# Four stages in a row on one core: the next stage opened inside the end of the one before

### What is the reference?

```python
    x = L0_attn_a_x
    x = x + _L0_attn_a_ref(_layernorm(x, axis=-1), ...)   # linear attention, 16 heads, features elu(q @ proj) + 1
    x = x + _L0_ffn_ref(_layernorm(x, axis=-1), ...)      # 8 experts, one is chosen for each token
    x = x + _L0_attn_b_ref(_layernorm(x, axis=-1), ...)   # retention, 8 heads, causal with decay, gated
    x = x + _L0_ffn_ref(_layernorm(x, axis=-1), ...)      # the same experts again
    return x
```

```python
        indices_s = jnp.argmax(gates, axis=1)
        scores = jnp.max(gates, axis=1)
        for e in range(E):
            mask = (indices_s == e).astype(x.dtype)[:, None]
            h = jax.nn.gelu(x @ w1[e] + b1[e], approximate=False)
            out = out + mask * (h @ w2[e] + b2[e])
        out = out * scores[:, None]
```

### Which lines change?

The engine programs of the stages are no longer separate blocks. An expert layer's program is cut into three opening steps (`begin`), which are called inside the last steps of the stage ahead, and the remaining blocks. Retention's opening (the layer norm, the projections and the rotation of its first two batches, and the loading back of the first half of the rows) is cut into pieces that each engine runs after given blocks of the first expert layer (`early(left)`, where `left` counts the blocks to the end). The second expert layer uses other PSUM banks, retention too; retention's working tiles no longer lie in the expert layer's buffers. The expert buffers `xT` and `hT` have 3 places where they had 4, and the ring of finished blocks has 42 places in the first expert layer, 47 in the second. Three semaphores, cut at blocks 20 and 39, count the stores home of the first layer, where there were two, cut at block 39. In the expert layers, logits and choice of the second part run at block 3 (before: at 1 and 2). The row statistics at the end of retention are spread out, so that GpSimd can root one group of eight tiles ahead of the last.

```diff
-XB, WB, YO = 8, 4, 47
+XB, WB, HB = 8, 4, 3
+YO = (42, 47)
...
+        back = dict(rows=xres, cuts=(20, 39), out=[sem(f"rows_out{i}") for i in range(3)], loaded=[sem(f"rows_in{i}") for i in range(3)])
+        final = dict(rows=out.rearrange("p t d -> (p t) d"), cuts=(31,), out=[sem(f"final_out{i}") for i in range(2)])
...
+        experts0 = experts(nc, ap, buf, moe, bulk, route0, back, flow, pool_of, ((0, 1), (2, 3), (4, 5), (6, 7)), const)
+        retain = retention(nc, ap, buf, moe, const, route0, route1, back, flow, sem, bulk, sb)
+        experts1 = experts(nc, ap, buf, moe, bulk, route1, final, flow, pool_of, ((3, 4), (7, 5), (0, 1), (6, 2)))
...
+        @block.vector
+        def _(dve):
+            ahead = retain["vector"](dve)
+            begin, blocks = experts0["vector"](dve, ahead)
+            attention["vector"](dve, begin)
+            blocks()
+            begin, blocks = experts1["vector"](dve)
+            ahead.main(begin)
+            blocks()
...
 # attention, end of the VectorE program
             features(b, U - 1)
+            begin(0)
             normalise(b, 0)
+            begin(1)
             normalise(b, 1)
+            begin(2)
             add(b)
...
 # expert layer, TensorE
+        def begin(step):
+            if step == 0:
+                pe.wait_ge(route.mapped, route.part(0) + 1)
+                rows_transpose(BASE)
+                rows_transpose(BASE + 1)
+            if step == 1:
+                hidden(BASE)
+            if step == 2:
+                rows_transpose(BASE + 2)
+                hidden(BASE + 1)
+
+        def blocks():
+            for j in range(BASE + 2, END):
...
+                if ahead:
+                    ahead.early(END - j)
...
 # expert layer, VectorE
-                if j - BASE == YO:
-                    dve.wait_ge(back["out"][0], 16 * (route.count[0] + E - 1))
+            reused = j - BASE - ring
+            if reused in (0,) + cuts:
+                n = chunk(reused)
+                dve.wait_ge(back["out"][n], 16 * (cuts[n] - reused))
...
 # retention, SyncE (it runs after the load of the block with that count left)
+        def early(left):
+            if left == 25:
+                rows_home(sp, before, back, 0)
+            if left in (25, 23, 21, 19):
+                g = (25 - left) // 2
+                load_rows(sp, buf, back, g, min(g, 1))
+
+        def main():
+            stack(0, 0, 1)
+            rows_home(sp, before, back, 1)
+            load_rows(sp, buf, back, 4, 2)
+            load_rows(sp, buf, back, 5, 2)
+            stack(1, 1, 1)
...
 # retention, GpSimd (after the store of the block with that count left)
+        def early(left):
+            if left == 28:
+                row_root(0)
+            if left == 15:
+                rest_of(0)
+                weigh(0, 0)
+            if left == 13:
+                low(0)
+            if left == 7:
+                rest_of(1)
+                weigh(1, 1)
+            if left == 5:
+                low(1)
...
 # retention, TensorE
+        def early(left):
+            if left == 18:
+                pe.wait_ge(flow["const"], 16 * len(const))
+                norm_transposes(0, 0)
+            if left == 16:
+                project(0, 0, 0)
+            if left == 14:
+                project(0, 0, 1)
+            if left == 13:
+                norm_transposes(1, 1)
+            if left == 11:
+                project(1, 1, 0)
+            if left == 9:
+                project(1, 1, 1)
+            if left == 6:
+                norm_transposes(2, 0)
...
 # retention, VectorE
+        def early(left):
+            if left == 21:
+                dve.wait_ge(bulk["zero"][1], 16 * ZCHUNKS)
+                normalised(0)
+            if left == 17:
+                normalised(1)
+            if left == 16:
+                turn(0, 0)
+            if left == 14:
+                turn(0, 1)
+                rotate(0)
+                running_sum(0)
...
+        def main(begin):
             rounds(dve, body)
+            route.stats(NB - 5)
+            route.stats(NB - 4)
             add(NB - 3)
             mean_square(NB - 1, 1)
             scale_heads(NB - 1)
+            dve.wait_ge(x_added, NB - 2)
+            route.stats(NB - 3)
             add(NB - 2)
+            begin(0)
             add(NB - 1)
             dve.wait_ge(x_added, NB)
-            for b in range(NB - 5, NB):
-                route.stats(b)
+            route.stats(NB - 2)
+            route.stats(NB - 1)
+            begin(1)
+            begin(2)
```

More of the change, by code:

```diff
@@ L1012, in _, with experts @@
                 route.stats(b)
-def expert_layer(nc, ap, buf, moe, bulk, route, back, flow, pool_of, block, const=None):
-    bank, ident = buf["bank"], buf["ident"]
+        return dict(sync=sync, gpsimd=gpsimd, tensor=tensor, scalar=scalar, vector=vector)
+def experts(nc, ap, buf, moe, bulk, route, back, flow, pool_of, banks, const=None):
+    ident = buf["ident"]
+    xT_bank, h_bank, y_bank, count_bank = ([buf["bank"][n] for n in pair] for pair in banks)
     width = LW if const else D
     wl, xl, const_ld = flow["wl"], flow["xl"], flow["const"]
-    home = LS if const else D
+    home, ring = (LS, YO[0]) if const else (D, YO[1])
     normed, xT_ps, xT_sb, h_ps, h_sb, y_ps, y_raw, y_row, y_sb = (flow[n] for n in (
@@ L1029, in expert_layer @@
     END, SPLIT = BASE + NBLK, BASE + route.blocks[0].stop
-    TOTALS, RANKS = bank[6][:, 0:route.count[1] * E], bank[7][:, 0:route.count[1] * E]
-    xb, wc, xn, xT, hT, yb, yo, oi = (pool_of[n] for n in ("xb", "wc", "xn", "xT", "hT", "yb", "yo", "oi"))
+    TOTALS, RANKS = (count_bank[i][:, 0:route.count[1] * E] for i in range(2))
+    xb, wc, xn, xT, hT, yb, oi = (pool_of[n] for n in ("xb", "wc", "xn", "xT", "hT", "yb", "oi"))
+    yo = pool_of["yo"][:, 0:ring * home].rearrange("p (y c) -> p y c", c=home)
@@ L1032, in expert_layer @@
     eb = moe["eb"]
[L1033 to L1096, removed]
@@ new lines, in experts, with chunk, sync @@
+    cuts = back["cuts"]
+    def chunk(i):
+        return sum(i >= cut for cut in cuts)
+    def sync(sp, ahead=None):
+        sp.wait_ge(route.scattered[0], route.all_scattered(0))
+        for j in range(BASE, END):
+            if j >= XB:
+                sp.wait_ge(y_sb, j - XB + 1)
+            if j == SPLIT:
+                sp.wait_ge(route.scattered[1], route.all_scattered(1))
+            at = (j - BASE) * P
+            sp.dma_start(xb[:, j % XB, :], moe["xdisp"][route.layer][at:at + P, :]).then_inc(xl[j % XB], 16)
+            if const and j == XB + 1:
+                for name, dst in const.items():
+                    to = dst[:, :, 0:D] if name == "wo" else dst[:]
+                    sp.dma_start(to, ap[name]).then_inc(const_ld, 16)
+            if ahead:
+                ahead.early(END - j)
+        if not ahead:
+            for done, first, last in zip(back["out"], (0,) + cuts, cuts + (NBLK,)):
+                sp.wait_ge(done, 16 * (last - first))
@@ new lines, in gpsimd, with finished @@
+    def gpsimd(pool, ahead=None):
+        def finished(j):
+            at = (j - BASE) % ring
+            pool.wait_ge(y_sb, j + 1)
+            pool.indirect_dma_start(back["rows"], bass.IndirectOffsetOnAxis(ap=oi[:, at:at + 1], axis=0),
+                                    yo[:, at, :], None, bounds_check=NT * P - 1,
+                                    oob_is_err=False).then_inc(back["out"][chunk(j - BASE)], 16)
+        route.scatter(pool, 1, route.parts[1].start, route.count[1])
+        for j in range(BASE, END):
+            finished(j)
+            if ahead:
+                ahead.early(END - j)
@@ L1103, in _ @@
                 hidden(j)
-                if j >= BASE + 2:
-                    result(j - 2)
+                result(j - 2)
+                if ahead:
+                    ahead.early(END - j)
             result(END - 2)
             result(END - 1)
[L1109 to L1131, removed]
-                gelu(j)
-                if j == BASE + 2:
@@ new lines, in scalar, with vector, normalise, copy_xT @@
+        return begin, blocks
+    def vector(dve, ahead=None):
+        def normalise(j):
+            x = xb[:, j % XB, :]
+            dve.wait_ge(xl[j % XB], 16 * (j // XB + 1))
+            if j >= 2:
+                dve.wait_ge(xT_ps, j - 1)
+            nc.vector.tensor_scalar(xn[:, j % 2, :], x[:, 0:D], x[:, MEAN:MEAN + 1], x[:, RSTD:RSTD + 1],
+                                    ALU.subtract, ALU.mult).then_inc(normed, 1)
+        def copy_xT(j):
+            dve.wait_ge(xT_ps, j + 1)
+            if j >= 3:
+                dve.wait_ge(h_ps, j - 2)
+            nc.vector.tensor_copy(xT[:, j % 3, :], xT_bank[j % 2][:, 0:P]).then_inc(xT_sb, 1)
+        def biased(j):
+            e = dve.value_load(eb[0:1, j - BASE:j - BASE + 1], min_val=0, max_val=E - 1)
+            dve.wait_ge(y_ps, j + 1)
+            nc.vector.tensor_tensor(yb[:, j % 2, 0:width], y_bank[j % 2][:, 0:width],
```

(195 more changed lines are left out.)

957 lines of the change are left out of this document (438 added, 519 removed).

### What does the profiler show before the change?

The page is one execution under the profiler, slowest core; times in us unless marked ns, Lnnn a source line. Parts: engine busy times, 40 slices in busy tenths (PEclk is TensorE's granted clock), DMA queues, the critical chain, the costliest instruction groups (busy, mean ns, idle before and its releaser), DMA issues.

```text
span 1384.8 us, 36086 instructions
## 1 busy us (share of the span) xinstructions
PE 1160.9 (84%) x10747; PEld 875.2 (63%) x10747; DVE 1033.0 (75%) x2745; ACT 891.4 (64%) x2091; POOL 809.8 (58%) x1161
## 2 busy tenths in 40 slices
PE   3877777777778888868997949999999998787997
PEld 2444444444444555448997936778777776687996
DVE  2999999999989888877664536788877775463564
ACT  2999999999868888865554514455544444443553
POOL 6444444444536566203777435887876888457774
PEclk9999999999979989889999958999999998898999
DMA  4998733334324433605775725433332443255663
GB/s 101 224 225 238 174 69 68 68 68 68 70 47 75 87 77 70 140 23 192 227 223 170 224 65 149 119 117 115 118 106 88 124 117 99 90 180 171 208 216 118
DMA packets 183511, 177.58 MB, mean 128 GB/s; under 512 B 24940, under 2 KB 150153, under 8 KB 182993
## 3 DMA queue, kind: packets, MB, share of 16 engines
q1 hardware_dynamic: 151680, 116.37, 34.8%
q10 hardware_dynamic: 22608, 41.29, 8.7%
q0 software_dynamic: 9088, 18.25, 4.6%
HBM read 79.69 MB, written 56.84 MB: 99 GB/s over the span
## 4 chain that ended last, share of the span: by engine, by line
PE 38%; POOL 18%; issue 18%; ACT 12%; DVE 10%; DMA 1%; DVEq 1%; SPq 1%; ACTq 0%; POOLq 0%
PE bank L1090 10%; PE bank L1080 9%; ACT a_ex L831 6%; POOL r_fac L1365 4%; POOL xdisp L237 3%; ACT a_neg L824 3%; DVE a_qphi L911 3%; PE bank L651 3%; PE bank L689 2%; PE bank L1420 2%; POOL r_parts L1361 1%; DVE a_kphi L911 1%; PE bank L1521 1%; PE bank L1072 1%; PE bank L676 1%
## 5 line engine op out<-in xcount | busy, mean ns | idle before, releaser
L831 ACT ACTIVATE a_ex<-a_neg 128x512 f32<-128x512 f32 x512 | 306.3, 630 | 2.2 <-DVE a_neg L897 2.1
L1116 ACT ACTIVATE f_hT<-bank,wc 128x128 f32<-128x128 f32 x624 | 177.8, 368 | 166.6 <-PE bank L1080 148.8
L824 ACT ACTIVATE a_neg<-bank 128x512 f32<-128x512 f32 x288 | 172.8, 600 | 61.0 <-PE bank L651 47.8
L550 POOL TENSOR_TENSOR a_rest<-a_qk,a_parts 128x512 f32<-128x512 f32 x32 | 37.2, 1162 | 243.9 <-ACT a_parts L800 243.9
L1080 PE MATMUL bank<-f_xT,wc 128*128 128x128 f32 x1248 | 172.1, 283 | 4.9 <-issue 4.5
L1090 PE MATMUL bank<-w2s,f_hT 128*128 x1248 | 175.2, 284 | 1.0 <-issue 0.6
L911 DVE SCALAR_TENSOR_TENSOR a_kphi<-bank,a_ex 128x512 f32<-128x512 f32 x256 | 169.4, 683 | 8.4 <-ACT a_ex L831 4.6
L911 DVE SCALAR_TENSOR_TENSOR a_qphi<-bank,a_ex 128x512 f32<-128x512 f32 x256 | 171.7, 682 | 2.2 <-ACT a_ex L831 2.2
L897 DVE TENSOR_SCALAR a_neg<-bank 128x512 f32<-128x512 f32 x224 | 153.3, 684 | 26.7 <-PE bank L651 22.9
L237 POOL DMA_INDIRECT xdisp<-row,posi x128 | 126.0, 984 | 76.4 <-DVE posi L321 40.7
L651 PE MATMUL bank<-a_pstk,a_stk 96*128 96x256 bf16 x512 | 103.1, 299 | 77.3 <-DVE a_qphi L911 47.4
(11 more groups left out here) (209 smaller groups left out, 2627.9 us busy)
## 6 DMA issues: line engine op xcount, KB each, us to landing
wc<-w1b ACTq DMA_DIRECT2D x156, 258.0 KB
a_stk<-a_bounce SPq DMA_DIRECT2D x192, 128.0 KB, 4.5
r_stk<-r_bounce SPq DMA_DIRECT2D x384, 64.0 KB
a_bounce<-a_parts SPq DMA_DIRECT2D x32, 384.0 KB, 2.3
r_bounce<-r_parts SPq DMA_DIRECT2D x96, 128.0 KB, 1.7
xdisp<-zrow SPq DMA_DIRECT2D x26, 429.0 KB, 7.9
xb<-xdisp SPq DMA_DIRECT2D x156, 71.5 KB
row<-xres SPq DMA_DIRECT2D x8, 568.0 KB, 7.3
```

The lines of the kernel that those rows point to most:

```text
L824: nc.scalar.activation(neg[:, s % 4, :], RING[s % 4][:], ACT.Relu, scale=-1.0).then_inc(neg_act, 1)
L831: nc.scalar.activation(ex[:, s % 4, :], neg[:, s % 4, :], ACT.Exp, scale=-1.0 if s % 2 == 0 or s == 9 else 1.0).then_inc(expd, 1)
L1116: nc.scalar.activation(hT[:, j % 4, k * P:(k + 1) * P], bank[2 + j % 2][:, k * P:(k + 1) * P], ACT.Gelu, bias=wc[:, j % WB, HID + k:HID + ...
```

### How long did it take before?

| what | value |
|---|---|
| median of 3 runs | 1386.08 us (1377.42 to 1386.46) |
| profiled execution, its own time | 1386.64 us |
| profiled execution, span | 1384.8 us |
| TensorE busy | 1160.9 us (84%) |
| VectorE busy | 1033.0 us (75%) |
| ScalarE busy | 891.4 us (64%) |
| GpSimd busy | 809.8 us (58%) |
| mean granted TensorE clock | 0.937 |
| twenty expert blocks in a row, 742.16 to 783.24 us | 41.08 us, 2.05 us each |

### Did it help?

The edit saved 1.1% of the run time.

The changed kernel took 1364.28 us (median of 4 runs, 1359.19 to 1378.14) where the kernel before took 1383.46 us (median of 4, 1377.42 to 1386.46): a ratio of 0.9888, with a 95% interval of 0.9845 to 0.9931 (the ratio goes by all the runs; the two medians alone would give 0.9861). The profiled execution took 1365.57 us.

The account below looks back on a forecast made before the run. Idle stretches at stage handovers, and what else holds the next stage, were taken to count. Gains 25 + 2 + 2 + 4 = 33 us, minus 3 us, gave 30 us less: 1356 us, range 1340 to 1370.

Parts of the forecast that it names:

- The gap at the second border: First expert layer to retention: of 34 us mostly idle or half-clock TensorE, about 4 us stay; some 25 us gained.
- The 2 us added for work no longer done at half clock: Second border: 2 us more gain, on top of the 25, as opening work no longer runs at half clock.
- The woven work in the blocks: Last 25 blocks of first expert layer: four projection halves and some transposes add an estimated 5 us of TensorE work.
- The wait for 39 stores: First expert layer: the output ring's wait, 726.61 to 735.40, should go, but the stall mostly moves to SyncE before block 54.
- ring and first border: First expert layer: shorter ring wait and earlier start of expert products, both mostly absorbed; 2 us gain for both.
- VectorE waiting on the early square roots of the rows: The DVE queue waits on the early row roots: 3 us of loss, taken off the summed gain.
- The third border: Retention to routing: one square-root group on GpSimd runs earlier, about 3.5 us, reaching the end; counted as 4 us gain.
- The strongest way to the other side: Early pieces, waits in in-order queues, stall expert blocks 1.5 us in each of 20; gain given back, 1386 us.

### Why was the prediction right in direction and about twice too large?

The prediction was 30 us less, and 1356 us; measured were 19.2 us less in the medians, and 15.5 us by the ratio of 0.9888. The time fell inside the range, whose upper end of 1370 us was wide enough for a gain half as large. "Faster by over 1%" is what the ratio says, but its interval ends at 0.9931, so it is not clear of noise. The mechanism that carried the sum was the right one, but several terms were mis-sized, and one cost was not in the sum. All times below that say "after attention's last exponential" count from its end in one traced execution of each kernel.

**The main cause.** Retention's first two batches are now opened inside the last blocks of the first expert layer. From the last expert product to retention's first scores it took 32.9 us before (796.1 to 829.0) and takes 5.5 us now: 27.4 us less. Of these, 9.0 us are given back because the expert layer itself ends later, 5.3 us because the second batch then comes 15.9 us after the first instead of 10.7, and 1.6 us by the third batch, whose scores come 228.3 us after attention's last exponential where they came at 239.7. That leaves 11.4 us. When retention adds its last rows it is 13.3 us, but the traces do not resolve this further: from the first scores to that add, the same retention program took 363.6 us in the kernel before and 358.3 us in that kernel with a finer count of the stores (the ring of finished blocks then waits for 20 stores home and not for 39). The other two borders and the ring are not needed for the gain: with the openings of both expert layers undone the ratio stayed 0.9888, and with the ring waiting for 39 stores again, all openings kept, it stayed 0.9886. But the weaving is not the only way to it either: with the finer count alone in the kernel before, and nothing woven, the third batch's scores came at 228.7 us, and the ratio was 0.9912.

**The gap at the second border** was put at 34 us of which 4 stay. It was 32.9, of which 5.5 stay. This step held. The 2 us added for work no longer done at half clock were counted twice: in the kernel before, a projection half took 2.09 us at a granted clock of 0.50 (800 to 820 us), and woven in it took 0.86 us, but the time of this work lies inside the gap.

```profile
805.34 2.09 PE bank L1420 x4
```

**The woven work in the blocks** was put at 5 us, the time of its TensorE instructions. It cost 4.7 us: with the wait for the stores taken away as well, the expert layer took 78.4 us from the bias of block 40 (counted from 0, ahead of all woven pieces) to its last product, against 73.7 us with the opening undone. The size held, but in part by luck. The estimate counted TensorE alone, and the chain shows VectorE on the path too: its rotation pieces, 0.64 and 0.70 us, stand ahead of the next block's normalisation in VectorE's queue, and TensorE waits for that normalisation.

**The wait for 39 stores** was expected to move from the ring to SyncE, and did, but it became dearer on the way. GpSimd issues a store every 1.28 us, starting when the second part's scatter is done, and that scatter started at 33.2 us after attention's last exponential where it had started at 31.9. SyncE now holds block 54 until block 38's store has landed at 731.72 us, and with a row load put in front that block lands only at 736.92; VectorE waits 10.9 us for it. From the bias of block 40 to the last product the ring's wait cost 9.8 us (83.6 us before, 73.8 with the finer count alone), and SyncE's wait, with the row loads behind it, costs 14.4 us (92.8 us in the changed kernel, 78.4 with the wait taken away). That is 4.6 us more, where the prediction had 2 us of gain for ring and first border and 3 us of loss for VectorE waiting on the early square roots of the rows, together 1 us more. In truth the finer count is worth 10.7 us of the expert layer when retention's opening is not woven in (185.0 to 174.3 us, with the count alone changed in the kernel before), and nothing when it is; the earlier start of the expert products is worth nothing either way (174.7 us with it and the finer count).

**The second batch** was not in the sum at all. SyncE's program issues the second batch's restacking behind the wait for the last store home and two row loads, and TensorE stood idle for 7.54 us before that batch's scores; this batch lost 5.3 us against the first. With the order turned around the gap fell to 8.2 us. Whether this shows in the time is open: the ratios were 0.9882 against 0.9888, and 0.9841 against 0.9832 where the wait for the stores was also gone.

**The third border** was put at 4 us, since one group of square roots runs earlier. It brought nothing: from retention's last add to the start of the next scatter it took 28.2 us before and 29.0 after. The roots were indeed ready earlier (4.8 us after the last add instead of 8.1), but the logits now stand behind the work of block 3 in VectorE's queue, and came 11.2 us after the last add instead of 8.1. Releasing a wait early is worth nothing when the instruction that waited stands later in its queue. The 2.7 us that the trace shows from the last add to the end (192.2 to 189.5) can't be put down to this border, as kernels with the old border took between 189.4 and 192.2 us there.

**The sum.** 30 us were forecast. At the first scores 26 of them should have been there, and 18.4 were: the gap gave 2.6 us less, the 2 us for the clock were counted twice, and the wait cost 3.6 us more (this adds up to within 0.6 us, over several traces). Behind that, the second batch took 5.3 us that no term had, and the third border's 4 us did not come.

**A smaller edit does most of it.** In the kernel before, counting the stores home in three lots, so that the ring waits for 20 and not 39 of them, gave a ratio of 0.9912 [0.9881, 0.9944] by itself; VectorE's wait of 8.6 us went away whole. How much the woven opening adds to that is not settled: the three kernels with the recount and without the early opening had 0.9884, 0.9912 and 0.9937, with traces in which the expert layer ended within about 1 us of each other (174.3 to 175.5 us) and the third batch's scores came at 228.7 to 230.6 us, against 0.9888 and 228.3 us for the whole. As far as these runs tell, it lies between nothing and about half a per cent.

The strongest way to the other side, early pieces that stall the blocks by 1.5 us each in 20 blocks, 30 us in all, was real in kind: against the kernel with the opening undone, the blocks took 19.1 us longer from block 40 on (92.8 against 73.7 us). But most of it was one wait of SyncE's and not twenty small ones, and it was less than the 27.4 us gained at the border.

### What carries over to other kernels?

Before weaving the opening of the next stage into the one before, look at what each early piece must wait for: if it is a count of transfers, it carries the same wait into an in-order queue that the old stage needs. Here that wait cost three times as much as the woven work (14.4 against 4.7 us), and a finer count in the kernel before gained about as much as the weaving. Look also at what the new order puts in front of the next piece of the same stage, as the row loads here in front of the second batch. An earlier start need not move the end: here the first expert products started 3.1 us earlier, but GpSimd's scatter did not, and by block 40 nothing of it was left (101.2 against 101.4 us). And when a wait is removed to price it, compare from a point behind whatever the removal displaced.

### What did the runs show of the hardware?

In the changed kernel the block load that SyncE issued right behind a row load of 568.0 KB took 4.71 us to land, and a store of one part behind two such loads 5.30 us. Elsewhere in the same trace a block load in the second expert layer took 1.85 us, and the parts' stores 2.3 us (median). With four such loads moved ahead into blocks 13 to 19, VectorE waited 1.61 us there for a block's rows, and the expert layer lost 7.0 us by block 40. A small transfer on the path should stand ahead of a large one that is not.

GpSimd's indirect stores took 2.13 and 2.11 us on the chain to land. The Trainium skill's page "DMA: Bandwidth & Descriptors" (Anatomy of one DMA) gives transfers issued by GpSimd a fixed cost of about 2.0 us; the trace agrees.

The same program's runs differed by up to 1.4% (1359.19 to 1378.14 us for the changed kernel, with mean granted clocks of 0.949 and 0.937), so differences of a few us had to be read from the traces, stage by stage.
